# A new order of the stages, chains in pieces, the tanh one unit sooner, and two shared turns of the stage bank

**Profiler page.** How to read it: one execution, slowest core, us unless ns; L and a number is a source line. 1 busy time by engine, 2 the same in 40 slices (tenths; PEclk the granted TensorE clock), 3 DMA queues, 4 the chain that set the end, 5 groups by cost and what they waited for, 6 DMA issues and landing times.

```text
span 1039.7 us, 20862 instructions
## 1 busy us (share of the span) xinstructions
PE 897.6 (86%) x7946; PEld 324.3 (31%) x7946; DVE 526.7 (51%) x1698; ACT 814.8 (78%) x884; POOL 186.2 (18%) x220
## 2 busy tenths in 40 slices
PE   5498898898989989898898889989898898989992
PEld 4133233332323323232333323333332333323221
DVE  6253555545456454555545455554645645455335
ACT  3398788787877878788887978878787887878990
POOL 0221303021030301303021030302103021130000
PEclk8599999998999999899999989999999999999995
DMA  5985644719264381744629264461825538173000
GB/s 109 170 126 103 115 74 76 107 51 132 55 102 67 75 117 46 121 71 74 105 56 127 55 110 61 95 106 50 125 63 87 82 72 122 44 117 51 7 6 6
DMA packets 83220, 86.72 MB, mean 83 GB/s; under 512 B 9267, under 2 KB 79508, under 8 KB 83092
## 3 DMA queue, kind: packets, MB, share of 16 engines
q1 hardware_dynamic: 81574, 84.73, 48.2%
q0 software_dynamic: 1536, 0.54, 0.3%
HBM read 60.04 MB, written 25.18 MB: 82 GB/s over the span
## 4 chain that ended last, share of the span: by engine, by line
PE 62%; DVE 14%; issue 10%; ACT 6%; DMA 4%; DVEq 2%; SPq 1%; POOL 0%; POOLq 0%
PE acc L632 29%; PE scores L616 15%; PE stage L529 5%; PE stage L538 5%; ACT probs L494 5%; DMA k_scratch<-k_parts 2%; DVE xn L872 2%; PE stage L645 2%; DVE gate_act L1025 2%; DVE k L813 1%; DVE x_scale L1005 1%; ACT gate_tanh L499 1%; DMA y_t<-ctx_t 1%; DVE k_parts L815 1%; DVE acc_sb L960 1%
## 5 line engine op out<-in xcount | busy, mean ns | idle before, releaser
L494 ACT ACTIVATE probs<-scores 128x1024 f32<-128x1024 f32 (+1 forms) x832 | 790.5, 1031 | 186.6 <-PE scores L616 186.4
L632 PE MATMUL acc<-probs,v_ones 128*18 128x512 f32 (+1 forms) x3328 | 451.4, 615 | 0.5
L616 PE MATMUL scores<-q_rows,k_rows 50*128 50x256 bf16 (+1 forms) x3328 | 264.9, 278 | 16.7 <-DMA q_rows<-s_scratch 13.2
L616 PEld LDWEIGHTS scores<-q_rows,k_rows 50*128 50x128 bf16 (+1 forms) x3328 | 131.3, 97 | 398.2 <-ACT probs L494 314.0
L427 POOL TENSOR_TENSOR rstd<-var_eps,minus_half 128x2 f32<-128x2 f32 x32 | 23.9, 748 | 391.5 <-DVE var_eps L868 391.5
L813 DVE TENSOR_SCALAR_CACHE_REDUCE k<-stage 128x512 f32<-128x512 f32 (+1 forms) x60 | 34.5, 576 | 110.5 <-PE stage L529 110.5
L632 PEld LDWEIGHTS acc<-probs,v_ones 128*18 128x18 f32 (+1 forms) x3328 | 56.3, 96 | 100.5 <-ACT probs L494 42.1
L437 POOL DMA_DIRECT2D s_scratch<-shift_parts x16 | 8.9, 558 | 349.0 <-DVE shift_parts L954 349.0
L857 DVE COPY v_ones<-stage 128x256 f32<-128x256 f32 (+1 forms) x120 | 39.3, 369 | 49.6 <-PE stage L538 45.9
L529 PE MATMUL stage<-y_t,kv_sb 97*128 97x512 f32 (+1 forms) x120 | 58.6, 571 | 0.9 <-DMA y_t<-ctx_t 0.9
L538 PE MATMUL stage<-kv_sb,y_t 97*128 97x128 f32 (+1 forms) x390 | 58.6, 289 | 0.0
(11 more groups left out here) (127 smaller groups left out, 650.8 us busy)
## 6 DMA issues: line engine op xcount, KB each, us to landing
k_rows<-k_scratch SPq DMA_DIRECT2D x192, 128.0 KB, 4.8
k_rows<-k_scratch SPq DMA_DIRECT2D x96, 144.2 KB, 5.7
k_scratch<-k_parts SPq DMA_DIRECT2D x32, 384.0 KB, 6.1
y_t<-ctx_t SPq DMA_DIRECT2D x15, 600.4 KB, 4.7
k_scratch<-k_parts SPq DMA_DIRECT2D x16, 432.8 KB, 6.7
q_rows<-q_scratch SPq DMA_DIRECT2D x96, 64.0 KB, 2.3
q_scratch<-q_parts SPq DMA_DIRECT2D x16, 192.0 KB, 6.9
x_in<-x SPq DMA_DIRECT2D x16, 128.0 KB, 4.6
```

Of the source, the lines that this page charges most:

```text
L494: act.activation(probs[0:n, probs_slot(par, u), :], scores[0:n, SLOTS[par][u], :], ACT.Exp, scale=SCORE_SCALE).then_inc(exped, 1)
L616: last = pe.matmul(scores[0:KEYS[t], SLOTS[par][u], a * BANK + i * SQ:a * BANK + (i + 1) * SQ], k_rows[rows, par, p, t * P:t * P + KEYS[t] ...
L632: last = pe.matmul(acc[32 * c:32 * c + VW, :], v_ones[0:n, par, t, g * STRIPS + c, :], pair, start=(t == 0), stop=(t == TILES - 1))
```

**Starting point.**

| of the profiled execution | value |
|---|---|
| its own time | 1041.66 us |
| span | 1039.7 us |
| granted TensorE clock, mean | 0.95 of full speed |
| PE (TensorE) busy | 897.6 us, 86% |
| ACT (ScalarE) busy | 814.8 us, 78% |
| DVE (VectorE) busy | 526.7 us, 51% |
| POOL (GpSimd) busy | 186.2 us, 18% |
| chain that ended last | PE 62%, DVE 14%, issue 10%, ACT 6%, DMA 4% |

**Reference program.**

```python
def _xattn(x, y, wq, bq, wk, bk, wv, bv, wo, bo):
    q, k, v = (heads(x @ wq + bq), heads(y @ wk + bk), heads(y @ wv + bv))
    attn = softmax(einsum('bhqd,bhkd->bhqk', q, k) / sqrt(8))
    return merge(einsum('bhqk,bhkd->bhqd', attn, v)) @ wo + bo

def _act_quant(x):
    scale = 127.0 / clip(max(abs(x), axis=-1, keepdims=True), 1e-05)
    return clip(round(x * scale), -128.0, 127.0) / scale

def _ffn(x, w_gate, w_up, w_down):          # every product: quantised activation, ternary weight
    gate = silu(_bitlinear(x, w_gate))
    return _bitlinear(gate * _bitlinear(x, w_up), w_down)

x = x + _xattn(_layernorm(x), ctx_768, ...)
x = x + _ffn(_layernorm(x), w_gate, w_up, w_down)
```

**Patch.**

`STAGE_AT` gets a new order. The last (65) keys share a turn of the stage bank with the queries, at unit 17, and the values of the last tile share one with the turned quantised x, at unit 23; each shared part lies in the right half of the bank (`k_stage`, `v_stage`). The quantising of x and of the hidden values is cut in pieces that VectorE runs between other readings, and the order of VectorE's iteration follows the new stages. ScalarE takes the tanh of a gate after the exponential of the unit before the gate's, not after that of the gate's own unit. The cut diff:

```diff
 SPLITS = [slice(0, BANK), slice(BANK, 2 * BANK), slice(2 * BANK, SK)]
-V_STEPS = [list(range(t, min(t + 4, TILES))) for t in range(0, TILES, 4)]
+
+V_STEPS = [[0, 1, 2, 3], [TILES - 1], [4, 5, 6, 7], [8, 9, 10, 11]]
 
 
 
@@ -77,13 +78,13 @@
 
 
 
-STAGE_AT = {"k0": 3, "out1": 5, "k1": 7, "o": 9, "wo": 11, "k2": 13, "k3": 15, "x": 17, "xq": 19, "gate0": 21,
-            "q": 23, "up0": 25, "v0": 27, "v1": 29, "bound": 31, "flag": 33, "out0": 35, "gate1": 37, "h0": 39,
-            "up1": 41, "v2": 43, "v3": 47, "h1": 49, "down": 51}
-MAXIMUM_AT = STAGE_AT["out0"]
+STAGE_AT = {"k0": 1, "out1": 5, "k1": 7, "o": 9, "wo": 11, "x": 13, "k2": 15, "q_k3": 17, "v0": 21,
+            "xq_v1": 23, "gate0": 25, "up0": 27, "v2": 29, "bound": 31, "flag": 33, "v3": 35, "h0": 37, "out0": 39,
+            "gate1": 41, "up1": 43, "h1": 49, "down": 51}
+MAXIMUM_AT = STAGE_AT["v3"]
...
-MLP_ORDER = ["out1", "o", "wo", "xq", "down"]
+MLP_ORDER = ["out1", "o", "wo", "xq_v1", "down"]
...
         k_first = score_banks[:len(CHUNKS)]
+
+        k_stage = [stage] * (len(CHUNKS) - 1) + [stage[:, SQ:BANK]]
+        v_stage = [stage, stage[:, SQ:BANK], stage, stage]
         v_first = [score_banks[4], score_banks[5], score_banks[0], score_banks[1]]
...
-                        if mlp and u == STAGE_AT[f"gate{t}"]:
+
+                        if mlp and u == STAGE_AT[f"gate{t}"] - 1:
                             tanh_gate(b - 1, t, stage)
...
                     if prep and u == STAGE_AT["x"]:
                         turn_x(n, stage_use(b, "x"))
-                    if prep and u == STAGE_AT["q"]:
-                        make_q(n, stage_use(b, "q"))
+                    if prep and u == STAGE_AT["q_k3"]:
+                        make_k(n, 3, stage_use(b, "q_k3"))
+                        make_q(n, None)
                     if prep and u == STAGE_AT["bound"]:
                         make_bound(n, stage_use(b, "bound"))
...
-                    if mlp and u == STAGE_AT["xq"]:
-                        turn_xq(f, stage_use(b, "xq"))
+                    if prep and u == STAGE_AT["xq_v1"]:
+                        make_v(n, 1, stage_use(b, "xq_v1"))
+                    if mlp and u == STAGE_AT["xq_v1"]:
+                        turn_xq(f, None if prep else stage_use(b, "xq_v1"))
...
-            def x_normal(n, par):
+            def x_bias(par):
+                dve.tensor_tensor(x_bo[:, par, :, :], x_in[:, :, :], bo_sb.unsqueeze(1).to_broadcast([P, TH, E]), ALU.add)
+
+            def x_normal(n):
                 dve.wait_ge(rstd_ready, n + 1)
-                if is_first(n):
-                    dve.wait_ge(consts_in, DMA)
-                dve.tensor_tensor(x_bo[:, par, :, :], x_in[:, :, :], bo_sb.unsqueeze(1).to_broadcast([P, TH, E]), ALU.add)
                 normalise(xn, x_in, moments, rstd).then_inc(xn_ready, 1)
...
-                dve.tensor_scalar(q32[:, :], stage[:, 0:SQ], bq_sb, None, ALU.add).then_inc(stage_free, 1)
+                taken = dve.tensor_scalar(q32[:, :], stage[:, 0:SQ], bq_sb, None, ALU.add)
+                if is_first(n):
+                    taken.then_inc(stage_free, 1)
...
-            def quantise_x(f):
-
+            def normalise_x(f):
                 dve.wait_ge(rstd2_ready, f + 1)
                 normalise(xn2, x2, moments2, rstd2)
+
+            def largest_x():
                 dve.drain()
                 dve.tensor_reduce(x_max[:, :], xn2[:, :, :], AX.X, ALU.max, apply_absolute_value=True)
+
+            def scale_x():
                 dve.drain()
                 scale_of(x_max, x_unit, x_scale)
                 dve.tensor_scalar(x_scale[:, :], x_scale[:, :], QMAX, None, ALU.mult)
                 dve.tensor_scalar(x_unit[:, :], x_unit[:, :], 1.0 / QMAX, None, ALU.mult)
-                dve.drain()
+
+            def round_x():
+                dve.drain()
+                for t in range(TH):
+                    dve.tensor_scalar(xn2[:, t, :], xn2[:, t, :], x_scale[:, t:t + 1], MAGIC, ALU.mult, ALU.add)
+                dve.drain()
+                dve.tensor_scalar(x_q[:, :, :], xn2[:, :, :], MAGIC, QMAX, ALU.subtract, ALU.min)
+                dve.drain().then_inc(xq_ready, 1)
+
+            def units_of_x():
                 dve.tensor_scalar(gate_half[:, :], x_unit[:, :], half_gate[:, 0:1], None, ALU.mult)
                 dve.tensor_scalar(up_unit[:, :], x_unit[:, :], w_mean[:, 1:2], None, ALU.mult)
-                for t in range(TH):
-                    dve.tensor_scalar(xn2[:, t, :], xn2[:, t, :], x_scale[:, t:t + 1], MAGIC, ALU.mult, ALU.add)
                 dve.drain()
                 dve.tensor_tensor(h_unit[:, :], gate_half[:, :], up_unit[:, :], ALU.mult)
-                dve.tensor_scalar(x_q[:, :, :], xn2[:, :, :], MAGIC, QMAX, ALU.subtract, ALU.min)
-                dve.drain().then_inc(xq_ready, 1)
-
-            def take_xq(f):
+
+            def take_xq(f, free=True):
                 dve.wait_ge(xq_turned, f + 1)
-                dve.tensor_copy(xq_t[:, :], stage_bf[:, 0:SQ]).then_inc(stage_free, 1)
+                taken = dve.tensor_copy(xq_t[:, :], stage_bf[:, 0:SQ])
+                if free:
+                    taken.then_inc(stage_free, 1)
                 dve.drain().then_inc(xq_t_ready, 1)
...
-            def quantise_h(f, *halves):
+            def largest_h(*halves):
                 cols = slice(halves[0], halves[-1] + 1)
                 dve.drain()
                 dve.tensor_reduce(h_max[:, cols], hid[:, cols, :], AX.X, ALU.max, apply_absolute_value=True)
+
+            def scale_h(*halves):
+                cols = slice(halves[0], halves[-1] + 1)
                 dve.drain()
                 dve.tensor_tensor(h_max[:, cols], h_max[:, cols], h_unit[:, cols], ALU.mult)
                 dve.drain()
@@ -1045,6 +1070,9 @@
                 dve.scalar_tensor_tensor(out=h_scale[:, cols], in0=h_scale[:, cols], scalar=QMAX, in1=h_unit[:, cols],
                                          op0=ALU.mult, op1=ALU.mult)
                 dve.tensor_scalar(out_unit[:, cols], out_unit[:, cols], down_unit[:, 0:1], None, ALU.mult)
+
+            def round_h(*halves):
+                cols = slice(halves[0], halves[-1] + 1)
                 dve.drain()
                 for t in halves:
...
@@ -1122,12 +1152,13 @@
                 n, f, other = b + 1, b - 1, 1 - par
                 if prep:
                     take_k(n, 0)
+                    x_moments(n)
                 else:
                     skip(1)
                 if mlp:
                     copy_acc(f, 1)
                 if prep:
-                    x_moments(n)
+                    x_normal(n)
                 if mlp:
                     take_out(f, 1)
                 else:
@@ -1138,48 +1169,53 @@
                     skip(1)
                 if mlp:
                     take_o(f)
+                    take_wo(f, other)
+                else:
+                    skip(2)
+                if prep:
+                    take_x(n)
+                    x_bias(other)
                 else:
                     skip(1)
                 if mlp:
-                    take_wo(f, other)
-                else:
-                    skip(1)
+                    normalise_x(f)
                 if prep:
-                    x_normal(n, other)
                     take_k(n, 2)
-                    take_k(n, 3)
-                else:
-                    skip(2)
-                if mlp:
-                    quantise_x(f)
-                if prep:
-                    take_x(n)
                 else:
                     skip(1)
                 if mlp:
-                    take_xq(f)
+                    largest_x()
+                if prep:
+                    take_q(n)
+                    take_k(n, 3)
                 else:
                     skip(1)
                 if mlp:
-                    take_gate(f, 0)
-                else:
-                    skip(1)
+                    scale_x()
+                    round_x()
                 if prep:
-                    take_q(n)
+                    take_v(n, other, 0)
                 else:
                     skip(1)
                 if mlp:
+                    units_of_x()
+                    take_xq(f, free=not prep)
+                if prep:
+                    take_v(n, other, 1)
+                    reach_of_q(n)
+                if mlp:
+                    take_gate(f, 0)
                     take_up(f, 0)
                 else:
-                    skip(1)
+                    skip(2)
                 if is_first(b):
                     sum_weights()
+                if mlp:
+                    largest_h(0)
                 if prep:
-                    take_v(n, other, 0)
-                    reach_of_q(n)
-                    take_v(n, other, 1)
-                else:
-                    skip(2)
+                    take_v(n, other, 2)
+                else:
+                    skip(1)
                 copy_acc(b, 0)
                 if prep:
```

(68 more changed lines are left out.)

**Effect.** The kernel now needs 2.9% less time.

The changed kernel took 1010.66 us (median of 4, 1004.9 to 1011.78) against 1039.7 us (median of 4): a ratio of 0.971, 95% interval 0.967 to 0.975. It is faster by 29 us, half of the 60 us that were forecast, and slower than the end of the forecast range, 1008 us.

The account below looks back on a forecast made before the run. TensorE was taken to set the pace, its remaining time waiting for VectorE to read the one stage bank. 1040 - 47 (waits) - 13 (clock) = 980 us, 8 times in 10 between 958 and 1008.

Parts of the forecast that it names:

- the four that the forecast named: TensorE's waits that the new order aims at: 37.5 + 21.7 + 13.0 + 10.1 = 82.3 us.
- 33 of the 37.5 us ahead of the turned x go: TensorE's largest wait: normalising and maximum before the queries, turn three steps behind the last keys, remove about 33 us.
- 13 us regained from the clock: TensorE's clock falls after the long wait, slowing matmuls; 13 us counted as regained over 14 batches.
- The tanh one unit sooner: Shortens the wait behind each gate by most of one exponential; counted within about 14 of 21.7 us.
- The forecast of 14 us for the waits ahead of the first turned hidden half: Earlier tanh, and first hidden half no longer waiting behind the second gate: about 14 of 21.7 us go.
- that new wait: Last values preceding the first turned hidden half; with keys released after the queries' split, new waits estimated at 6 us.
- The wait for VectorE's copy of acc: First keys at unit 1 let this copy start earlier: about 6 of 13.0 us go.
- The 10.1 us behind the first gate: Stay: the queries' reach stands between last values and first gate, so the first up projection waits instead.
- The feared convoy: VectorE's strict order queues chains, two places costing some 3 us a batch each, lowering the clock: 1060 us; slower: 0.04.
- 47 were forecast: Net TensorE waits removed: 33 + 14 + 6 - 6 = 47 us.

**Why the prediction was right in direction and missed the size.**

**The main cause.** The new order shortens TensorE's waits for the stage bank: the four that the forecast named fell from 82.3 us to 54.7, by 28 us, which is nearly all of the 30 us that the span lost. It would have brought more, but GpSimd's split of the last keys (1.21, 0.67 and 1.28 us) runs exactly beside VectorE's scaling and rounding of x and stretches three of its instructions from 0.17, 0.17 and 0.28 to 1.17, 0.48 and 1.35 us. Behind them, in the same VectorE order, stands the reading of the first values, and TensorE waited for that 2.1 us in every batch, 29.3 us in all; in 12 of the 14 batches its matmuls then ran at the lower clock for a while. When GpSimd was made to wait with this split for the batch's first tanh, and nothing else changed, the three instructions took their short times, the wait went, the clock stayed full in eleven of twelve windows, and the kernel took 969.85 us in place of 1010.66. That is shown. How much the shared turns of the bank, the cut chains and the order of the stages each brought was not measured separately.

**What bounds the kernel** was read rightly: TensorE's work did not change (897.6 us busy before, 885.8 us after and an estimated 14 us of missing records), and what was saved was waiting.

**"33 of the 37.5 us ahead of the turned x go": this step failed.** The wait became one of 29.3 us in the same turn, so 8 us went. The forecast took it that three of TensorE's steps are enough for the chain from the last keys to the rounded x, at the short times. From the reading of the queries, which stands ahead of the last keys, that chain ran from 420.17 to 426.88 us, 6.7 us, and the reading of the first values came behind it; TensorE had come to the shared turn at 425.7 (its matmul began at 427.81 after 2.08 us of idle). Without the 2.4 us of stretching the chain would be 4.3 us long; with the split held it took 4.4 us, and the first values were read just before TensorE came. The slow forms were in the trace of before: the scale of x took 0.91 us on 128x2 numbers, where its sister instruction took 0.16, and half of the normalising took 1.27 where the other half took 0.34. The forecast took them for the chain's own price; they were waiting for GpSimd: with the split held in that kernel the scale took 0.17 us and both halves 0.35.

**"13 us regained from the clock": failed with it.** The mean granted clock was 0.948 after and 0.95 before. In the batch shown, four matmuls (eight records) that begin 3 us behind the long wait still take 1.91 us. With the split held, TensorE's busy time fell by 19 us against the changed kernel, and by 17 against the kernel before if the missing 14 us are added, so the term was right in kind and hung on the step above.

**The tanh one unit sooner** was rightly counted as a gain: with it put back behind the gate's own unit the kernel took 1028.3 us, 17.6 us more, and the waits behind the gate rose from 9.7 to 33.6 us. The forecast of 14 us for the waits ahead of the first turned hidden half came out as 21.7 - 11.1 = 10.6, since the last values now stand in the way; that new wait had been put in at part of 6 us.

**The wait for VectorE's copy of acc** fell by 13.0 - 4.6 = 8.4 us, where 6 were expected. **The 10.1 us behind the first gate** were to stay and move to the first up projection. The sum fits, 9.7 us, but in part by luck: only 4.2 us of it stand ahead of the first up projection, in 8 batches, and 5.5 us ahead of the second, by the timeline. The measured terms are 8.2 + 10.6 + 8.4 + 0.4 = 27.6 us, against 30 us of span.

**The feared convoy**, that VectorE's strict order makes its chains queue behind each other and the kernel slower, did not come. VectorE's order alone does not fill the time: the wait vanished when GpSimd stood back, with the order as it is. What is left of it is part of the waits for the gate's reading, 17.0 us with the split held: the 0.65 us ahead of most first up projections, where VectorE is at the reach of the queries when the tanh is done.

**Order and collision together.** The same hold in the old order gave 20 us (1019.97), though the held split there stops the queries' split instead; the new order on top of that gave 50 (969.85); the new order alone 29. With the split held in the new order, the four waits come to 33.4 us, 49 fewer than before, where 47 were forecast. The forecast of 980 us was thus near what the new order brings without the collision, for a kernel that had it.

**What to carry to other kernels.**

Before a chain of small VectorE instructions is moved, lay GpSimd's instructions beside it: a line of one shape whose minimum and median differ several times over (169 and 906 ns here) can be waiting inside an instruction, which counts as busy. When the chain sets a wait of TensorE, move GpSimd's work to where VectorE reads PSUM or reduces; a semaphore that GpSimd waits for was worth 41 us here. Look again after the move: in the old order the same semaphore put the split beside another chain of VectorE and was worth 20 us. Price a wait that leaves TensorE idle with the slow matmuls behind it, and count them as regained only if the wait really goes.

**What was not expected of the hardware.**

GpSimd's instruction does not slow VectorE in proportion, it stops it: 128x2 numbers took 1.17 us beside a GpSimd subtraction of 1.21 us, and 0.17 us without. A subtraction of two SBUF tensors is hit too: with the split held in the old order, the queries' `q_rest` took 1.34 us beside it and 0.43 without. The chain of x was not the only place: in the changed kernel half of the normalising of the next x took up to 1.12 us in place of 0.34 beside the split of the first keys, and no wait of TensorE is put down to that. Not every instruction is stopped. With the split held in the new order, GpSimd ran beside the gate's reading, the product with the up projection and the maximum of the hidden values, and these took 0.69 us, as they do without the hold:

```profile
409.31 1.21 POOL L455 TENSOR_TENSOR k_rest<-k,k_parts 128x577 f32<-128x577 f32 x1 [13.65 <-ACT gate_tanh L505]
409.56 0.69 DVE L1049 SCALAR_TENSOR_TENSOR gate_act<-gate_tanh,stage 128x512 f32<-128x512 f32 x1
...
410.64 0.67 POOL L457 CAST k_parts<-k_rest 128x577 bf16<-128x577 f32 x1
410.73 0.69 DVE L1057 TENSOR_TENSOR hid<-stage,gate_act 128x512 f32<-128x512 f32 x1 [0.48 <-PE stage L693]
411.45 1.28 POOL L459 TENSOR_TENSOR k_parts<-k_rest,k_parts 128x577 bf16<-128x577 f32 x1
411.52 0.69 DVE L1064 TENSOR_REDUCE h_max<-hid 128x1 f32<-128x512 f32 x1
```

The Trainium skill, in "SBUF — State Buffer", section "Who interferes with whom", says that VectorE and GpSimd share a pair of SBUF ports as an exclusive lock: `tensor_scalar` can run in a mode with two ports, and then whichever engine issues first holds the pair for its whole instruction and blocks the other; a VectorE instruction with at most one SBUF input outside those modes does not contend. The traces fit both, 1.17 against 0.17 us behind a GpSimd instruction that began first, and 0.69 us unchanged; in which mode an instruction ran, no trace shows.

The clock did not fall behind every long wait. In the kernel before, one wait of 2.65 us was followed by four matmuls in 1.84 us (granted clock 0.50), another of 2.66 us by four in 0.98 (1.00); of the 14 waits ahead of the turned x, seven had slow matmuls right behind them. With the split held in the new order, where the longest wait for the gate's reading was 2.0 us and nearly all were under 0.9, eleven of twelve windows were at full clock.
